# Max subtraction and output bias of an attention block as 128-row matmuls, padded with zero rows

## The chip, the cores and the metric

One NeuronCore of a Trainium2 chip runs the whole program. The metric is the device time of one execution in microseconds, as the median over runs. Beside it stands one profiled execution of the same program, from which all rows below are read.

## The reference

A transformer block: cross-attention and a mixture-of-experts feed-forward layer, each on a normalized input and added to the residual. Inputs are `x` of 4 x 1024 x 256 and a context of 4 x 64 x 192, in float32. Cut to what matters:

```
q = layernorm(x) @ Wq + bq                    # 16 heads of 16 columns
k, v = ctx @ Wk + bk, ctx @ Wv + bv           # 64 keys for each batch entry
attn = softmax(clip(q @ k.T * 16**-0.5, -10000, 10000))
x = x + (attn @ v) @ Wo + bo
...                                           # router: the best 2 of 8 experts
x = x + shared_swiglu(layernorm(x)) + routed_swiglu(layernorm(x))
```

## The kernel before

The 4096 rows of `x` are 32 tiles of 128 rows. Every float32 operand of a matmul is split in a high and a low half of float16, and three products (high-high, high-low, low-high) are added in PSUM. The program has no scheduler: each engine (`pe`, `dve`, `act`, `pool`, `sp`) has its own list of instructions in a fixed order, and semaphores join them.

The first part loads and splits the inputs, normalizes `x`, projects keys, values and queries, and scores rows against keys to find each row's maximum for each head. On GpSimd (`pool`) this part is the constants, which count the semaphore `const_ready` up to `N_CONST`, and then low halves: `normal_low`, `query_low`, `keys`, `values_low`, and the low half of the output weights.

Then come `NU` = 16 attention units of 256 rows of `x`, which go through all engines like a pipeline. This text counts them from 0. In unit `u`:

- TensorE writes `scores(u)`, transposed: 24 matmuls with 32 rows each. Row group `r` (of four) holds two heads in each of the halves, and the four groups write `bank[0]` to `bank[3]`. In units 4 to 11 a 128-row row-score matmul for a late row maximum follows (`late_scores`).
- VectorE clips the four banks in place (`clip`, L1130).
- For each `r`, TensorE runs `weigh(u - 2, r)`, twelve narrow products of probabilities and values with 34 or 32 columns, and then `subtract_max(u, r)`: two matmuls which add minus the row maximum to `bank[r]`. Their stationary operand is `neg_ind`, whose rows pick the two heads of the row group; the moving operand is `m_t`, the transposed maxima, held once for each row group with zero rows between. Both are taken from the 32 rows of group `r`.
- ScalarE takes the exponentials of each bank (`exps`, L902) and casts them to float16 (`cast_p`, L909); GpSimd forms the low halves (L730). A ring of six tiles lies between ScalarE and GpSimd.
- VectorE divides the values of unit `u - 2` by the sums (`normalise`), adds the output of unit `u - 5` to the residual and takes its moments (`rows_of`).
- TensorE ends its unit with `project(u - 4)`: one matmul of 512 columns over 64 rows that writes the bias (`bo_hl`, high half in row 0 and low half in row 32, the others zero), and twelve 128-row matmuls of 256 columns.

All of TensorE's matmuls outside transposes go through the helper `mm`, so they share line L1544 and are told apart by tiles and shapes: `qx,arena` 32-row is the scores, `arena,qx` the row scores, `arena` 32-row the subtraction, `arena` of 34 or 32 columns the value products, `arena` of 256 columns on 128 rows the projection, `arena,ones_h` the bias. Where consecutive groups have the same tiles, as value products and subtractions have, a timeline shows them as one row under the first one's shape.

After the attention come the second normalization, the shared experts, the routing, and the routed experts with gathers and scatters.

Of the kernel before, what the change touches and what calls it, by code (L numbers as in the profile page):

```python
# [5 lines left out]
ALU = mybir.AluOpType  # L6
# [3 lines left out]
F16 = mybir.dt.float16  # L10
I32 = mybir.dt.int32

P = 128
# [4 lines left out]
def build(nc, x, ctx_t, wq, bq, wk, bk, wv, bv, wo, bo, gate_t, w_all, out):  # L18
    B, N, C = x.shape
# [49 lines left out]
    with ExitStack() as ctx:  # L69
# [3 lines left out]
        def sem(name):  # L73
            return ctx.enter_context(nc.semaphore(name))
# [82 lines left out]
        bo_hl = carve([UT, C], F16, P // 2)  # L157
# [5 lines left out]
        k_to = used[0]  # L163
        k_blk = carve([2, B, HF, HH, KV], F16)
        v_blk_h = carve([B, HD // 2, OW], F16)
        v_blk_l = carve([B, HD // 2, 2 * D], F16)
        neg_ind = carve([HF, 2, KV], F16)
# [84 lines left out]
        const_ready = sem("const_ready")  # L252
        k_loaded = sem("k_loaded")
# [106 lines left out]
        N_CONST = 29  # L360
# [226 lines left out]
        def _(pool):  # L587
            pool.memset(ident[:, :], 0.0).then_inc(const_ready, 1)
            pool.memset(head_mask, 1.0).then_inc(const_ready, 1)
            pool.memset(neg_ind, 0.0).then_inc(const_ready, 1)  # L590
# [24 lines left out]
            pool.wait_ge(const_ready, 19)  # L615
# [7 lines left out]
            pool.wait_ge(const_ready, 22)  # L623
# [3 lines left out]
            for r in range(RT):  # L627
                rows = neg_ind[r * RP:(r + 1) * RP]
                pool.wait_ge(const_ready, N_CONST - 6 + r)
                pool.affine_select(out=rows, in_=rows, compare_op=ALU.not_equal, fill=-1.0, base=-2 * r,  # L630
                                   pattern=[[-HH, HF], [-1, 2], [0, KV]],
                                   channel_multiplier=1).then_inc(const_ready, 1)
            for h2 in range(2):
                pool.wait_ge(const_ready, N_CONST - 2 + h2)
                pool.memset(v_blk_h[h2 * KV:(h2 + 1) * KV, :, :, 2 * D + h2:2 * D + h2 + 1], 1.0).then_inc(const_ready, 1)
            def normal_low(n):

                pool.wait_ge(xnh_ready, n + 1)
                pool.tensor_tensor(xn_hl[:, n % 3, :, 1], xn[:, n % 2], xn_hl[:, n % 3, :, 0],  # L639
                                   ALU.subtract).then_inc(xnl_ready, 1)  # L640
# [33 lines left out]
            for n in range(NG):  # L674
                query_low(n)
                if n + 3 < NG:
                    normal_low(n + 3)
                if n < B - 1:
                    keys(0, n + 1)
                if n == 2:  # L680
                    pool.tensor_tensor(k_l, k_f, k_h, ALU.subtract).then_inc(kl_ready, 1)
                if n == 3:
                    keys(1, 0)
                if n == 5:
                    pool.wait_ge(gate_hi, 1)
                    pool.tensor_tensor(gate_hl[:, :, 1], gate_f[:, :, :], gate_hl[:, :, 0],
                                       ALU.subtract).then_inc(gate_split, 1)
                    pool.wait_ge(wo_hi, 1)
                    pool.tensor_tensor(wo_hl[:, 1], wo_f, wo_hl[:, 0], ALU.subtract).then_inc(wo_lo, 1)
                if n == 6:  # L690
                    pool.wait_ge(vh_ready, 1)
                if n in (6, 7):
                    pool.wait_ge(ql_ready, HF * (n + 1))
                    values_low(n - 6)
                    pool.wait_ge(vblk_ready, n - 5)
# [846 lines left out]
        def _(pe):  # L1542
# [124 lines left out]
            def subtract_max(u, r):  # L1667
                pe.wait_ge(mt_copied, u * UC // GC + 1)
                pe.wait_ge(st_clipped, RT * u + r + 1)
                rows = slice(r * RP, (r + 1) * RP)  # L1670
                for hf in range(HF):
                    ins = mm(bank[r][:, bass.ts(hf, UC)], neg_ind[rows, hf].rearrange("p a k -> p (a k)"),
                             m_t[rows, bass.ts(u, UC)], False, True)
# [36 lines left out]
            def project(u):  # L1710
# [8 lines left out]
                mm(bank[6][:, :], ones_h[0:P // 2, :], bo_hl.rearrange("p t c -> p (t c)"), True, False)  # L1719
# [257 lines left out]
```

## Time and profile before

| | us |
|---|---|
| median of 3 runs | 671.09 |
| lowest and highest run | 671.08, 671.54 |
| profiled execution, from its first to its last instruction | 674.0 |
| TensorE busy in it | 600.2 (89%) |
| GpSimd busy in it | 394.7 (59%) |
| VectorE busy in it | 417.2 (62%) |
| ScalarE busy in it | 346.7 (51%) |

The profiled execution is known by its span alone, 674.0 us; it lies 2.9 us above the median of the runs. Its rows give durations; the runs give the time that counts. Busy time of TensorE includes overlapped ends of matmuls. The mean clock granted to TensorE over the span was 0.932, where 1 is 2.4 GHz and 0.5 is 1.2 GHz.

### The profile page before, as it was taken

To read this page: it belongs to the slowest core of one execution; us is meant where nothing else is said; L and a number is where in the kernel's file an instruction comes from. 1 tells how busy PE (TensorE), PEld (TensorE's weight loads), DVE (VectorE), ACT (ScalarE), POOL (GpSimd) and SP (SyncE) were. 2 spreads that over 40 slices of the span, in tenths; PEclk is the share of its full clock that TensorE was granted. 3 is DMA by queue.
4 is the path that set the end of the run, shared out by engine and by line. 5 is a ranking of instruction groups with operands and counts; after the bars stand their busy time and mean duration, and the time that the engine had idled before them with its cause. 6 is when DMAs were issued, how large, how long until landed. Compare 5 with 4: busy or idle time off the path is not lost.

```text
span 674.0 us, 15448 instructions
## 1 busy us (share of the span) xinstructions
PE 600.2 (89%) x5212; PEld 406.8 (60%) x5212; DVE 417.2 (62%) x928; ACT 346.7 (51%) x572; POOL 394.7 (59%) x333
## 2 busy tenths in 40 slices
PE   3698679999998999998879999999999999999990
PEld 1243235565565655554545778787878787878860
DVE  5998775897676854899964444444544544444540
ACT  3988387697678874654454333333333333333330
POOL 6589589888763122431372546666757665657542
PEclk9899865797659999999999999999999999999995
DMA  8443501143226889875556545666665666655532
GB/s 269 87 77 78 143 1 34 32 111 66 33 33 167 198 178 257 279 137 122 130 134 97 112 79 98 96 107 89 105 91 104 97 102 91 109 89 96 100 36 33
DMA packets 121102, 72.44 MB, mean 107 GB/s; under 512 B 91779, under 2 KB 114246, under 8 KB 121030
## 3 DMA queue, kind: packets, MB, share of 16 engines
q1 hardware_dynamic: 101974, 44.01, 29.0%
q0 software_dynamic: 19056, 27.43, 24.5%
q8 instruction: 49, 0.80, 0.5%
q14 instruction: 23, 0.19, 0.1%
HBM read 29.47 MB, written 22.15 MB: 77 GB/s over the span
## 4 chain that ended last, share of the span: by engine, by line
PE 47%; DVE 13%; POOL 12%; issue 8%; SPq 7%; ACT 7%; DMA 4%; POOLq 0%; ACTq 0%; DVEq 0%
PE bank L1544 46%; POOL arena L730 5%; SPq L550 5%; DMA out<-w_stage,map_i 3%; DVE hidden L1434 2%; DVE bank L1442 2%; POOL arena L723 2%; POOL arena L639 2%; PE bank L1910 1%; ACT arena L825 1%; POOL arena L653 1%; POOL qx L646 1%; DVE arena L1406 1%; DVE bank L1130 1%; ACT arena L927 1%
## 5 line engine op out<-in xcount | busy, mean ns | idle before, releaser
L1544 PE MATMUL bank<-arena 128*128 128x34 f16 (+6 forms) x1282 | 135.4, 249 | 30.2 <-DMA arena<-in_bk 7.4
L1544 PE MATMUL bank<-qx,arena 128*128 128x256 f16 (+1 forms) x1584 | 157.8, 289 | 2.3 <-DVE arena L1095 1.0
L754 POOL DMA_INDIRECT out<-w_stage,map_i x71 | 114.2, 1609 | 72.3 <-DMA out<-w_stage,map_i 33.6
L1544 PEld LDWEIGHTS bank<-qx,arena 128*128 (+1 forms) x1584 | 126.2, 101 | 23.9 <-issue 8.1
L1544 PEld LDWEIGHTS bank<-arena 128*128 128x128 f16 (+2 forms) x1282 | 72.7, 106 | 82.4 <-issue 39.7
L1513 DVE TENSOR_TENSOR hidden<-bank,hidden 128x512 f32<-128x512 f32 x71 | 49.1, 691 | 107.8 <-ACT hidden L1027 107.8
L741 POOL DMA_INDIRECT qx<-rows_d,map_i x71 | 75.1, 1057 | 55.9 <-DVE lane_w L1505 30.6
L1027 ACT ACTIVATE hidden<-bank 128x512 f32<-128x512 f32 x71 | 42.5, 598 | 125.6 <-PE bank L1544 125.6
L1544 PE MATMUL bank<-arena,w_stage 128*128 x852 | 104.8, 273 | 1.5 <-ACT w_stage L1033 1.2
L1544 PEld LDWEIGHTS bank<-arena,w_stage 128*128 128x128 f16 x852 | 82.0, 98 | 18.7 <-issue 4.9
L1544 PE MATMUL bank<-qx,w_sh 128*128 128x512 f16 x384 | 89.2, 379 | 4.5 <-DVE hidden L1434 2.7
L730 POOL TENSOR_TENSOR arena<-hidden,arena 128x512 f16<-128x512 f32 x64 | 74.3, 1182 | 20.4 <-ACT arena L909 20.2
L1544 PE MATMUL bank<-arena,qx 128*128 (+1 forms) x316 | 83.5, 388 | 2.9 <-DVE arena L1095 1.3
L708 POOL TENSOR_TENSOR arena<-w_stage,arena 128x1024 f16<-128x1024 f32 x12 | 26.4, 2202 | 87.8 <-ACT arena L895 87.8
L1532 DVE TENSOR_TENSOR w_stage<-hidden,w_stage 128x512 f16<-128x512 f32 x71 | 49.3, 695 | 44.7 <-ACT w_stage L1039 44.6
L1544 PEld LDWEIGHTS bank<-qx,w_sh 128*128 128x128 f16 x384 | 36.7, 98 | 45.1 <-DVE hidden L1434 6.9
L1039 ACT CAST w_stage<-hidden 128x512 f16<-128x512 f32 x71 | 43.9, 619 | 38.6 <-DVE hidden L1513 37.9
L902 ACT ACTIVATE hidden<-bank,arena 128x512 f32<-128x512 f32 x64 | 43.4, 688 | 33.1 <-PE bank L1544 28.8
L1544 PEld LDWEIGHTS bank<-arena,qx 128*128 128x128 f16 x316 | 31.0, 99 | 42.7 <-issue 13.7
L1130 DVE TENSOR_SCALAR bank<-bank 128x512 f32<-128x512 f32 x64 | 40.0, 692 | 21.2 <-PE bank L1544 20.9
L1544 PE MATMUL bank<-w_sh,hidden 128*128 128x256 f16 x384 | 47.0, 272 | 5.8 <-ACT x_sb L1009 5.7
L1544 PEld LDWEIGHTS bank<-w_sh,hidden 128*128 128x128 f16 x384 | 36.5, 98 | 15.4 <-issue 6.5
(194 smaller groups left out, 701.3 us busy)
## 6 DMA issues: line engine op xcount, KB each, us to landing
w_stage<-in_w_all SPq DMA_DIRECT2D x27, 512.0 KB, 3.9
out<-x_sb POOLq DMA_DIRECT2D x16, 512.0 KB, 6.9
x_sb<-in_x SPq DMA_DIRECT2D x8, 512.0 KB, 6.8
rows_d<-arena SPq DMA_DIRECT2D x8, 512.0 KB, 4.0
qx<-rows_d,map_i POOLq DMA_INDIRECT x71, 3.2
qx<-qx SPq DMA_TRANSPOSE x71, 4.0
out<-w_stage,map_i POOLq DMA_INDIRECT x71, 4.0
arena<-arena SPq DMA_TRANSPOSE x56, 2.5
```

Of the source, the lines that this page charges most:

```text
L550: sp.dma_start_transpose(qx[:, :, :, bass.ts(GT * g + t, P)].rearrange("p s h t -> p (s h) t"), x2_hl[g % XB][:, t].rearrange("p a c -> p ...
L708: pool.tensor_tensor(w[:, 1], w_stage[:, q % 4, :], w[:, 0], ALU.subtract).then_inc(w_lo[q % 4], 1)
L730: pool.tensor_tensor(p_l[:, u % PB, r], p_f[:, k % FB], p_h[:, u % PB, r], ALU.subtract).then_inc(pl_ready, 1)
L741: pool.indirect_dma_start(out=gathered(r), out_offset=None, in_=rows_d, in_offset=bass.IndirectOffsetOnAxis(ap=map_i[:, 0, i:i + 1], axis= ...
L754: pool.indirect_dma_start(out=out, out_offset=bass.IndirectOffsetOnAxis(ap=map_i[:, 1, i:i + 1], axis=0), in_=y_sb[:, r], in_offset=None, ...
L902: act.activation(p_f[:, k % FB], bank[r][:, :], ACT.Exp, scale=exp_scale).then_inc(exp_ready, 1)
L1027: act.activation(act_g[:, k % 2], bank[k % 2][:, :], ACT.Silu).then_inc(sp_silu, 1)
L1039: act.copy(h_sp[:, k % 3, 0], h_f[:, k % 2]).then_inc(sp_hh, 1)
L1130: dve.tensor_scalar(bank[r][:, :], bank[r][:, :], CLIP, -CLIP, ALU.min, ALU.max).then_inc(st_clipped, 1)
L1513: dve.tensor_tensor(h_f[:, k % 2], bank[2 + k % 2][:, :], act_g[:, k % 2], ALU.mult).then_inc(sp_h, 1)
L1532: dve.tensor_tensor(h_sp[:, k % 3, 1], h_f[:, k % 2], h_sp[:, k % 3, 0], ALU.subtract).then_inc(sp_hl, 1)
L1544: return pe.matmul(o, a, b, start=first, stop=last, skip_group_check=not check)
```

## The change

The subtraction and the bias get matmuls over all 128 rows. `neg_ind` becomes four matrices of 128 rows, one for each row group, whose rows outside the group are zero; it moves from a place of its own onto that of `k_f`, whose last reader is the low half of the keys. GpSimd therefore fills it later, in `negative_rows`, behind the split of the output weights, with a memset of 1,024 columns and four selects of 256 columns over 128 partitions, where a memset of 256 columns and four selects over 32 partitions were among the constants. TensorE waits for it once (`neg_ready`). `bo_hl` gets 128 rows, of which 126 are zero.

```
-        bo_hl = carve([UT, C], F16, P // 2)
+        bo_hl = carve([UT, C], F16)
...
+        neg_ind = arena[:, k_from:k_from + RT * HF * 2 * KV].rearrange(
+            "p (r h a k) -> p r h a k", r=RT, h=HF, a=2)
...
-        neg_ind = carve([HF, 2, KV], F16)
...
-        N_CONST = 29
+        N_CONST = 24
...
-            pool.memset(neg_ind, 0.0).then_inc(const_ready, 1)
...
-            for r in range(RT):
-                rows = neg_ind[r * RP:(r + 1) * RP]
-                pool.wait_ge(const_ready, N_CONST - 6 + r)
-                pool.affine_select(out=rows, in_=rows, compare_op=ALU.not_equal, fill=-1.0, base=-2 * r,
-                                   pattern=[[-HH, HF], [-1, 2], [0, KV]],
-                                   channel_multiplier=1).then_inc(const_ready, 1)
...
+            def negative_rows():
+
+                pool.wait_ge(kl_ready, 1)
+                pool.wait_ge(kh_ready, 1)
+                pool.memset(neg_ind, 0.0).then_inc(neg_ready, 1)
+                pool.wait_ge(neg_ready, 1)
+                for r in range(RT):
+                    at = neg_ind[:, r]
+                    pool.affine_select(out=at, in_=at, compare_op=ALU.not_equal, fill=-1.0, base=-(RP + 2) * r,
+                                       pattern=[[-HH, HF], [-1, 2], [0, KV]],
+                                       channel_multiplier=1).then_inc(neg_ready, 1)
...
+                if n == 5:
+                    negative_rows()
                 if n == 6:
                     pool.wait_ge(vh_ready, 1)
...
-                rows = slice(r * RP, (r + 1) * RP)
+                if u == 0 and r == 0:
+                    pe.wait_ge(neg_ready, RT + 1)
                 for hf in range(HF):
-                    ins = mm(bank[r][:, bass.ts(hf, UC)], neg_ind[rows, hf].rearrange("p a k -> p (a k)"),
-                             m_t[rows, bass.ts(u, UC)], False, True)
+                    ins = mm(bank[r][:, bass.ts(hf, UC)], neg_ind[:, r, hf].rearrange("p a k -> p (a k)"),
+                             m_t[:, bass.ts(u, UC)], False, True)
...
-                mm(bank[6][:, :], ones_h[0:P // 2, :], bo_hl.rearrange("p t c -> p (t c)"), True, False)
+                mm(bank[6][:, :], ones_h[:, :], bo_hl.rearrange("p t c -> p (t c)"), True, False)
```

## Rows read from the trace of the kernel before

**Rows 1.** The page: span, granted clock in 40 slices, chain by line.

```profile
span 674.0 us, 15448 instructions
...
PEclk9899865797659999999999999999999999999995
...
PE bank L1544 46%; POOL arena L730 5%; SPq L550 5%; DMA out<-w_stage,map_i 3%; DVE hidden L1434 2%; DVE bank L1442 2%; POOL arena L723 2%; POOL arena L639 2%; PE bank L1910 1%; ACT arena L825 1%; POOL arena L653 1%; POOL qx L646 1%; DVE arena L1406 1%; DVE bank L1130 1%; ACT arena L927 1%
```

**Rows 2.** Stretches from clip to clip: length, busy (instructions) by engine, clock, DMA.

```profile
94.23:102.89 8.66, 6.01 (x87) 3.27 (x88) 3.62 (x9) 7.71 (x12) 8.66 (x9) 0.50 0.01 2
...
109.61:118.21 8.60, 8.60 (x96) 4.70 (x96) 4.22 (x10) 7.09 (x12) 8.31 (x8) 0.54 0.17 33
118.21:125.05 6.84, 6.27 (x107) 4.14 (x106) 6.74 (x16) 5.33 (x9) 4.86 (x5) 1.00 0.20 41
...
133.29:139.40 6.11, 6.11 (x95) 3.83 (x96) 5.69 (x15) 4.55 (x8) 3.49 (x5) 0.89 0.27 48
139.40:145.30 5.90, 5.61 (x94) 3.62 (x93) 5.68 (x15) 5.33 (x10) 5.61 (x6) 1.00 0.40 112
...
166.15:175.34 9.19, 8.40 (x100) 4.80 (x100) 5.08 (x14) 5.33 (x9) 8.13 (x8) 0.64 0.25 30
...
183.05:191.30 8.25, 7.77 (x96) 4.44 (x96) 7.49 (x29) 5.33 (x9) 5.90 (x6) 0.67 0.16 32
...
118.21:191.30 73.09, 68.87 (x944) 41.91 (x944) 58.82 (x155) 53.33 (x90) 58.52 (x52) 0.80 0.28 59
```

**Rows 3.** TensorE's timeline, at half clock and at full clock.

```profile
109.55 0.61 PE L1544 MATMUL bank<-arena,qx 128*128 128x512 f16 x1
109.94 4.05 PE L1544 MATMUL bank<-arena 128*128 128x34 f16 x56
113.93 0.60 PE L1544 MATMUL bank<-arena,ones_h 64*128 64x512 f16 x1
114.46 2.74 PE L1544 MATMUL bank<-arena 128*128 128x256 f16 x12
...
142.70 0.39 PE L1544 MATMUL bank<-arena,ones_h 64*128 64x512 f16 x1
143.02 1.48 PE L1544 MATMUL bank<-arena 128*128 128x256 f16 x12
...
145.34 0.38 PE L1544 MATMUL bank<-arena,qx 128*128 128x512 f16 x1
145.55 1.11 PE L1544 MATMUL bank<-arena 128*128 128x34 f16 x16
```

**Rows 4.** ScalarE's timeline: exponentials at half clock and at full clock.

```profile
107.31 0.69 ACT L902 ACTIVATE hidden<-bank,arena 128x512 f32<-128x512 f32 x1 [0.30 <-PE bank L1544]
...
140.66 2.84 ACT L902 ACTIVATE hidden<-bank,arena 128x512 f32<-128x512 f32 x4 [0.48 <-PE bank L1544]
```

**Rows 5.** Stretches on either side of a fall of the clock, as rows 2.

```profile
152.00:155.00 3.00, 2.96 (x47) 1.81 (x48) 2.96 (x6) 2.46 (x4) 3.00 (x4) 1.00 0.59 168
155.20:158.40 3.20, 3.20 (x35) 1.92 (x32) 1.75 (x7) 2.67 (x6) 2.92 (x4) 0.50 0.41 82
```

**Rows 6.** VectorE's timeline: the first clips of two units.

```profile
139.40 2.49 DVE L1130 TENSOR_SCALAR bank<-bank 128x512 f32<-128x512 f32 x4 [0.32 <-PE bank L1544]
...
191.30 1.29 DVE L1130 TENSOR_SCALAR bank<-bank 128x512 f32<-128x512 f32 x2 [0.24 <-PE bank L1544]
```

**Rows 7.** GpSimd: its waits from 105 to 198 us, then its timeline.

```profile
POOL arena L730 <- ACT arena L909: 18.3, 12, 3.4
...
7.47 2.09 POOL L630 TENSOR_SCALAR_AFFINE_SELECT arena<-arena 32x256 f16<-32x256 f16 x4
...
15.06 2.12 POOL L639 TENSOR_TENSOR arena<-arena 128x1024 f16<-128x1024 f32 x1 [4.93 <-ACT arena L831]
...
69.87 2.31 POOL L646 TENSOR_TENSOR qx<-arena,qx 128x512 f16<-128x512 f32 x2 [1.97 <-ACT qx L851]
...
79.08 1.16 POOL L646 TENSOR_TENSOR qx<-arena,qx 128x512 f16<-128x512 f32 x1 [5.61 <-ACT qx L851]
```

In a stretch's row the busy times stand in the order TensorE's matmuls (PE), its weight loads (PEld), VectorE (DVE), ScalarE (ACT), GpSimd (POOL); then the granted clock, the share of the DMA engines, and GB/s. In a timeline's row stand the start, the length, engine, line, operation, tiles and shape, the count, and in brackets the idle time before the first and what ended it.

More of the change, by code:

```diff
@@ L163, in build @@
         k_to = used[0]
+        neg_ind = arena[:, k_from:k_from + RT * HF * 2 * KV].rearrange(
+            "p (r h a k) -> p r h a k", r=RT, h=HF, a=2)
+        assert RT * HF * 2 * KV <= 2 * HF * BK
         k_blk = carve([2, B, HF, HH, KV], F16)
@@ L252, in build @@
         const_ready = sem("const_ready")
+        neg_ready = sem("neg_ready")
         k_loaded = sem("k_loaded")
@@ L614, in _ @@
                       allow_small_or_imprecise_dtypes=True).then_inc(const_ready, 1)
-            pool.wait_ge(const_ready, 19)
+            pool.wait_ge(const_ready, 18)
             pool.affine_select(out=tri[:, :], in_=tri[:, :], compare_op=ALU.is_gt, fill=0.0, base=0,
@@ L622, in _ @@
                                pattern=[[-D, HH]], channel_multiplier=1).then_inc(const_ready, 1)
-            pool.wait_ge(const_ready, 22)
+            pool.wait_ge(const_ready, 21)
             pool.affine_select(out=head_mask, in_=head_mask, compare_op=ALU.is_ge, fill=0.0, base=D - 1,
                                pattern=[[D, HH]], channel_multiplier=-1).then_inc(const_ready, 1)
-            for r in range(RT):
-                rows = neg_ind[r * RP:(r + 1) * RP]
-                pool.wait_ge(const_ready, N_CONST - 6 + r)
-                pool.affine_select(out=rows, in_=rows, compare_op=ALU.not_equal, fill=-1.0, base=-2 * r,
-                                   pattern=[[-HH, HF], [-1, 2], [0, KV]],
-                                   channel_multiplier=1).then_inc(const_ready, 1)
             for h2 in range(2):
```

## The prediction

> **What bounds the kernel now.** The page comes first: its slices of granted clock [rows 1] stand at full speed in the last three quarters of the span and drop only in the first third. That third holds the inputs and the sixteen attention units, the only part that the change touches. Next I cut the trace into attention units, from the first clip of one unit to the first clip of the next [rows 2], because each unit does the same work and its length can be compared with the busy time of each engine. The reader is to see two kinds of unit there. Where the clock is granted in full (the unit from 139.40), it lasts 5.90 us and VectorE and GpSimd are nearly full. Where the mean clock is 0.54 (unit 4, from 109.61) the unit lasts 8.60 us, TensorE is busy for all of it, and VectorE idles half of the time. Units 5 to 14 together take 73.09 us at a mean clock of 0.80. The wait list agrees: in this stretch GpSimd waits 18.3 us in 12 pieces for ScalarE's casts [rows 7], and these come behind exponentials that wait for TensorE [rows 4]. Before unit 4 it is different: the unit from 94.23 is one in which GpSimd is busy 8.66 of 8.66 us, so TensorE isn't the bound there. So: units 4 and later are set by TensorE at its lower level, 1.2 GHz, and by VectorE and GpSimd when it is at 2.4 GHz.
>
> Last I read TensorE's and ScalarE's timelines of one unit at either level [rows 3, 4], for the price of a change between 32-, 64- and 128-row matmuls, and two stretches around a fall of the clock [rows 5].
>
> **The change, part by part.**
>
> *Columns streamed.* Eight subtractions of 256 columns a unit and the bias of 512 columns keep their columns and get more rows. Rows 3 price columns alone: a 128-row matmul of 512 columns is followed by the next after 0.21 us at the full clock (145.34 to 145.55) and 0.39 us at half (109.55 to 109.94). The bias has 64 rows and the same 512 columns and is itself recorded at 0.39 us, as the 128-row one is (0.38). So more rows cost nothing in streaming; the upper bound, a weight load left in the open, is rival 4.
>
> *Changes of row shape.* The 64-row bias is followed by the 128-row projection after 0.32 us at the full clock and 0.53 us at half, where the columns account for 0.21 and 0.39: a change of shape costs 0.11 and 0.14 us [rows 3]. The subtraction gives a second price. ScalarE's exponentials follow one another at TensorE's pace: at the full clock four take 2.84 us, (2.84 - 0.69) / 3 = 0.72 us a step; at half a step is 0.69 + 0.30 idle = 0.99 us [rows 4]. A step holds two subtractions of 256 columns (0.21 or 0.39 us), twelve narrow value products and two changes; 0.51 or 0.60 us are left for the last two items, so a change costs at most 0.25 or 0.30 us. The bias is the nearer row, being a single change with no products beside it. A unit has eleven changes: into and out of the scores, into and out of four subtractions, and out of the bias. Afterwards the scores alone have 32 rows and two are left. Nine at 0.12 us are 1.1 us a unit, at either level roughly; the bounds are 1.0 (0.11 each) and 2.2 (0.25 each).
>
> *What 1.1 us is worth.* In a unit at the full clock nearly nothing: the unit from 133.29 lasts 6.11 us and VectorE idled 0.32 us before the next clip [rows 6], so VectorE itself needs 5.79 us, and GpSimd 5.61 us [rows 2]. At half clock a unit gets 1.1 us shorter.
>
> *The clock.* This is the larger term, and the trace shows it only indirectly. From 152 to 155 us the clock was full, and the engine ran narrow value products with 32-row subtractions between them; then it fell, and the next stretch, the 128-row projection, was granted half [rows 5]. Unit 4 ends with such a projection (from 114.46), and unit 5 behind it ran at 1.00 [rows 2, 3]. So falls come behind the subtractions and rises behind the projection. Recorded busy time doesn't tell the levels apart (8.60 of 8.60 us in unit 4 at 0.54). I read this as: a 32-row matmul that runs alone does less to hold the clock than one on all rows. The subtractions would then do as much as other matmuls, in a shorter unit. [...] I take the full clock from unit 5 on. The bounds: no change of level at all (rival 1), and full level from unit 4 on.
>
> The Trainium skill can be read otherwise: by "TensorE: Matmul & The Clock Gate", Part 1, What's actually happening, the gate follows how busy the array has been of late. Taken as recorded busy time, that makes the engine less busy after the change, and the clock would not gain; this is rival 2. The trace speaks for rows instead, by unit 4.
>
> *The sum.* Unit 5 stays at 6.84 us, for VectorE is busy 6.74 of it (it splits a weight there). Units 6 to 11 go to VectorE's 5.79 us: 34.74. Units 12 and 13 have no late maximum; VectorE needs 5.08 us in unit 12 and GpSimd's 5.61 us is next: 11.22. Unit 14 ends with a chain of small VectorE operations for the second normalization and idles only 0.24 us [rows 6]: 8.25 - 0.24 = 8.01. Together 60.81 against 73.09: 12.3 us. Unit 4 is still granted half and loses nine changes: 1.1 us. The last unit's four exponentials, at half clock too, save three steps of 0.30 us: 0.9 us. That makes 14.3 us. Once the stall on TensorE is gone, VectorE is late next, then GpSimd.
>
> *The subtraction's weights on GpSimd.* Four selects of 256 columns leave the start (2.09 us) together with one memset; they lie ahead of 4.93 us of idle time [rows 7], so this gains nothing. Five instructions come in after the split of the output weights: four selects at 0.52 us a step, and a memset of 1,024 columns, at most four select steps; 2.1 to 4.2 us in all. Behind them on GpSimd's queue are the queries' low half (69.87), the values' low half and the last queries (79.08). These idled 1.97 and 5.61 us before, so up to 7.6 us are covered; without that cover the attention would start up to 4.2 us later. TensorE waits for these weights once, at the first subtraction of unit 0; begun at 67.9 us, where the idle time begins, they are done by 72.1, and unit 0 comes behind the row at 79.08. If a select over 128 partitions cost four times one over 32, it would be 4 x 2.1 + 2.1 = 10.4 us, at most 2.8 over the cover. I take nothing.
>
> *After the attention* the chain runs through the SP queue's transposes (5% of the span) and then TensorE [rows 1]; both hang on the attention's end, and nothing there starts at a fixed time, so I take the gain to reach the end in full. On its own span: 674.0 - 14.3 = 659.7 us. That span is 2.9 us above the median of the runs, so for the median 671.1 - 14.3 = **656.8 us**.
>
> **The rivals.**
>
> 1. *The clock stays as it was and only the changes of shape go.* For it: no row shows a padded subtraction. Units 4, 6 and 10 to 13, which TensorE fills, lose 1.1 us each (6.6), units 7, 8, 9 and 14 their idle 0.32, 0.1, 0.1 and 0.24, the last unit 0.9: 8.3 us, **662.8 us**.
> 2. *The clock falls for good.* The engine, less busy, is granted half in all of units 4 to 14. Unit 4's 8.60 less 1.1 is 7.5 us; units 12 and 13 lack the row scores, 7.1; unit 14 keeps VectorE's 8.0: 8 x 7.5 + 14.2 + 8.0 = 82.2 against 81.7 now, less 0.9 at the end: **670.7 us**, no change. For it: a shorter record of busy time. Against it: unit 4 was busy throughout and still at half.
> 3. *Part of the gain is lost behind the attention*, in the SP queue's transposes and weight loads. Half lost gives **664 us**. Against it: these are issued in the order in which the attention delivers.
> 4. *Slower: a 128-row weight load can't run ahead.* A 32-row matmul leaves three row groups free, in which the next weights may load; padded, each of the eight subtractions would show its load, about 0.11 us by the gap behind the bias if that gap is a load and not a change of shape, and no change would be saved: 0.9 us a unit on top of 5.90, twelve units: +10.6, **681.7 us**. It decides once the loads cost more than the 1.1 us of changes removed. Against it: the twelve 128-row projections load new weights each and take 1.48 us at full clock, 0.12 us for 256 columns [rows 3], with no gap to hold a load.
>
> The Trainium skill warns of padding from another side: "TensorE: Matmul & The Clock Gate", Why this matters for your kernels, has small-row matmuls put into distinct row groups so that they run at once. Padding gives that up. By this rule three of four pairs, 0.21 us each, would be lost per unit, some 10 us in sixteen units, and the sum would be a gain of 4 us, 667 us. The trace doesn't bear it out for the subtractions: they stand 0.72 us apart, with 128-row value products between them.
>
> **How the numbers follow.** The forecast has 0.62, rivals 1 to 4 in turn 0.20, 0.05, 0.08 and 0.05. The forecast's own range is 653 to 660: the changes at 0.11 to 0.25 (1 us in unit 4), unit 4 at full clock (2 us more), or one or two units falling back (2 us each). The range for 8 in 10 takes in rival 1 and most of rival 3: 652 to 666 us. A measurement of this kernel can tell 0.2%, 1.3 us, from no change. Faster by more: the forecast and rivals 1 and 3, 0.90; within: 0.05; slower: 0.05.
>
> **What would show it.** Right: a granted clock of 1.00 from about 117 us to the end of the attention; units 6 to 11 at 5.8 us with VectorE full; 0.21 us from the bias to the projection; GpSimd's wait for the casts down from 18.3 to about 4 us; the first feed-forward matmul some 14 us earlier. Half clock in units 10 to 13 with units of 6.5 us would show rival 1; a gap of 0.1 us or more ahead of each subtraction rival 4. It is wrong if units stay near 7 us at the full clock, or if the SP queue's transposes don't move with the attention's end.

## The result, and the profile after

The changed kernel takes 667.0 us, the median of 20 runs (662.6 to 671.0), against 671.09 us for the kernel before (20 runs, 667.0 to 674.3). The ratio is 0.9941, with a 95% interval of 0.9920 to 0.9962: faster by 0.6%, or 4 us. The forecast was 656.8 us with a range from 652 to 666, so the size was wrong: less than a third of the gain came. The ratios of the table below are of undisturbed executions alone: that of e2 leaves out its four longest of 11, the profiled one among them, and that of e5 its longest of 12.

The profiled execution of the changed kernel has a span of 668.1 us, 5.9 less than the one of before. Its page gives the span and the granted clock in 40 slices:

```profile
span 668.1 us, 15449 instructions
...
PEclk9999987999879998998999999999999999999996
```

The clock did most of what was forecast. Where it stood at 5 to 7 tenths before [rows 1], it now drops to 7 and 8; it is 1.00 in units 5 to 11 and 14, and 0.86 and 0.93 in units 12 and 13. The stretches from clip to clip show where this helped and where it did not (columns as in the rows of before; units 3, 4, 5, 6, 8, 12, 13, 14, and then units 5 to 14 together):

```profile
99.94:112.49 12.55, 4.31 (x93) 3.26 (x93) 12.25 (x11) 6.05 (x10) 11.54 (x10) 0.77 0.19 33
112.49:118.47 5.98, 5.15 (x82) 4.00 (x83) 4.20 (x11) 4.34 (x8) 1.01 (x1) 0.71 0.12 26
118.47:126.32 7.85, 5.88 (x107) 4.47 (x106) 7.75 (x15) 6.09 (x11) 7.85 (x8) 1.00 0.19 36
126.32:132.01 5.69, 4.62 (x81) 3.57 (x81) 5.59 (x15) 4.44 (x8) 4.70 (x5) 1.00 0.23 46
137.72:143.42 5.70, 5.24 (x94) 4.11 (x94) 5.60 (x15) 5.10 (x10) 5.62 (x6) 1.00 0.50 141
160.54:169.69 9.15, 6.37 (x100) 4.57 (x100) 5.10 (x15) 5.77 (x11) 9.15 (x9) 0.86 0.22 45
169.69:175.72 6.03, 5.07 (x97) 3.99 (x98) 5.41 (x15) 4.50 (x8) 3.40 (x4) 0.93 0.23 46
175.72:183.65 7.93, 5.40 (x105) 4.21 (x104) 7.42 (x29) 5.76 (x11) 7.52 (x8) 1.00 0.16 33
118.47:183.65 65.18, 53.57 (x953) 41.48 (x952) 59.27 (x155) 52.05 (x92) 60.77 (x55) 0.97 0.30 67
```

Units 6 to 11 last 5.69 to 5.71 us at the full clock (forecast 5.79), with TensorE busy for some 5 us of it. The mean clock over units 5 to 14 is 0.97 instead of 0.80, and the stretch is 65.18 instead of 73.09 us [rows 2]. But three things stand against that in this profile.

**Unit 3 is 12.55 us long**; in the kernel before it was 6.72 (102.89 to 109.61). TensorE works for 4.31 us of it. VectorE counts as busy for nearly all of it, 8.47 us with one instruction: the low half of weight block 0 (`split_lo`, L1200). Here are VectorE's and then GpSimd's timelines of that unit:

```profile
104.10 8.47 DVE L1200 TENSOR_TENSOR w_sh<-w_stage,w_sh 128x1024 f16<-128x1024 f32 x1
112.49 0.69 DVE L1140 TENSOR_SCALAR bank<-bank 128x512 f32<-128x512 f32 x1
```

```profile
103.81 2.12 POOL L718 TENSOR_TENSOR w_sh<-w_stage,w_sh 128x1024 f16<-128x1024 f32 x1
105.89 3.37 POOL L740 TENSOR_TENSOR arena<-hidden,arena 128x512 f16<-128x512 f32 x3
109.22 1.15 POOL L733 TENSOR_TENSOR arena<-arena 128x512 f16<-128x512 f32 x1
110.33 1.15 POOL L740 TENSOR_TENSOR arena<-hidden,arena 128x512 f16<-128x512 f32 x1
117.46 1.16 POOL L740 TENSOR_TENSOR arena<-hidden,arena 128x512 f16<-128x512 f32 x1 [5.97 <-ACT arena L919]
```

The split is recorded from 104.10 to 112.57. GpSimd's operations follow one another without a gap from 103.81 to 111.48, and the split ends 1.09 us behind the last of them. That is just under the 1.21 us which the same operation takes by itself. So VectorE waited for six operations of GpSimd, and with it the clips, TensorE, ScalarE and in the end GpSimd (5.97 us idle).

In the kernel before this split took 1.69 us. Its lines, VectorE's and then GpSimd's:

```profile
107.85 1.69 DVE L1190 TENSOR_TENSOR w_sh<-w_stage,w_sh 128x1024 f16<-128x1024 f32 x1
```

```profile
106.34 2.12 POOL L708 TENSOR_TENSOR w_sh<-w_stage,w_sh 128x1024 f16<-128x1024 f32 x1
108.58 4.20 POOL L730 TENSOR_TENSOR arena<-hidden,arena 128x512 f16<-128x512 f32 x3
```

It too came while GpSimd's operation on the weights ran, and it too ended 1.09 us behind the operation for which it had waited (109.54 against 108.45). Here that was only one: GpSimd's next operation came 0.13 us later, with ScalarE's cast, and the first of its three took 1.98 us instead of 1.15, as the split was in front of it.

**Unit 12 is 9.15 us long**, as before (9.19), although the clock was full when it began. TensorE's timeline shows why:

```profile
165.87 0.40 PE L1601 MATMUL bank<-ident,arena 128*128 128x128 f16 x4 [2.31 <-POOL arena L711]
166.10 0.38 PE L1554 MATMUL bank<-arena,ones_h 128*128 128x512 f16 x1
166.32 1.94 PE L1554 MATMUL bank<-arena 128*128 128x256 f16 x12
```

The last transposes of the maxima wait 2.31 us for GpSimd's late clip (`clip_late`, L711), which stands in GpSimd's queue behind splits of probabilities:

```profile
164.75 1.06 POOL L711 TENSOR_SCALAR arena<-arena 128x256 f16<-128x256 f32 x1
```

GpSimd is busy for 9.15 of 9.15 us. Behind this wait the clock falls, for the projection takes 1.94 us where it takes 1.47 at full clock.

**The shared experts.** From the start of their first 512-column matmul (tiles `qx,w_sh`) to the start of the last it takes 152.72 us, from 199.44 to 352.16. Before it took 148.64 us, from 207.59 to 356.23. So 8.15 us arrive there and 4.07 leave.

The sum by span, against the kernel before: -2.5 ahead of the first clip, -0.5 in units 0 to 2, +5.8 in unit 3, -2.6 in unit 4, -7.9 in units 5 to 14, -0.5 from there to the shared experts, +4.1 in them, -1.8 behind: -5.9 us. The 2.5 us ahead of the first clip are scatter: the first clip comes at 80.75 us in the profile of the kernel before, and at 78.33 in that of e4 below, which is the kernel before with one wait of GpSimd in unit 3.

Of the forecast's smaller signs, the first is the gap behind the bias, here in TensorE's timeline of a unit at full clock:

```profile
146.65 0.38 PE L1554 MATMUL bank<-arena,ones_h 128*128 128x512 f16 x1 [0.21 <-DVE x_sb L1180]
146.86 1.47 PE L1554 MATMUL bank<-arena 128*128 128x256 f16 x12
```

The projection follows after 0.21 us, as 128-row matmuls of that width follow each other. GpSimd's wait for the casts, from the list of waits from 105 to 198 us (total, times, longest), fell from 18.3 us in 12 pieces [rows 7] to 13.0 in 5, of which the hold-up in unit 3 alone makes 6.0:

```profile
POOL arena L740 <- ACT arena L919: 13.0, 5, 6.0
```

The weights of the subtraction cost GpSimd 2.5 us ahead of an idle time, in its timeline, and nothing waits for them:

```profile
67.16 0.95 POOL L636 MEMSET arena<- 128x1024 f16 x1
68.26 1.54 POOL L640 TENSOR_SCALAR_AFFINE_SELECT arena<-arena 128x256 f16<-128x256 f16 x4
70.87 2.32 POOL L654 TENSOR_TENSOR qx<-arena,qx 128x512 f16<-128x512 f32 x2 [1.07 <-ACT qx L861]
```

### The profile page after: what moved, and what is told of

Its sections match the earlier page's. It is cut to its first block, busy times and chain, and to the rows that moved or that the text cites. A ratio compares the mean times of both kernels' runs of the same rounds, so it can differ in the third digit from the quotient of the medians.

```text
span 668.1 us, 15449 instructions
## 1 busy us (share of the span) xinstructions
PE 579.2 (87%) x5212; PEld 407.9 (61%) x5212; DVE 425.0 (64%) x928; ACT 344.2 (52%) x572; POOL 392.9 (59%) x333
## 4 chain that ended last, share of the span: by engine, by line
PE 43%; DVE 18%; POOL 12%; issue 11%; DMA 9%; ACT 4%; SPq 2%; POOLq 0%; ACTq 0%; DVEq 0%
PE bank L1554 42%; DMA out<-w_stage,map_i 7%; POOL arena L740 6%; POOL arena L733 2%; DVE bank L1452 2%; DVE arena L1068 2%; POOL out L764 1%; DVE hidden L1444 1%; DVE arena L1105 1%; SPq L553 1%; DVE bank L1140 1%; DMA qx<-arena 1%; PE bank L1921 1%; POOL qx L751 1%; POOL arena L647 1%
## 5 line engine op out<-in xcount | busy, mean ns | idle before, releaser
L1554 PE MATMUL bank<-qx,arena 128*128 128x256 f16 (+1 forms) x1584 | 154.4, 278 | 3.1 <-DVE arena L1105 1.1
L1554 PE MATMUL bank<-arena 128*128 128x34 f16 (+5 forms) x1282 | 116.1, 233 | 38.9 <-DVE bank L1140 16.7
L1554 PEld LDWEIGHTS bank<-arena 128*128 128x128 f16 (+1 forms) x1282 | 73.3, 102 | 72.3 <-issue 35.9
L1554 PE MATMUL bank<-qx,w_sh 128*128 128x512 f16 x384 | 92.5, 390 | 3.4 <-ACT qx L925 1.7
L912 ACT ACTIVATE hidden<-bank,arena 128x512 f32<-128x512 f32 x64 | 40.4, 688 | 29.6 <-PE bank L1554 25.7
L1554 PE MATMUL bank<-w_sh,hidden 128*128 128x256 f16 x384 | 48.5, 278 | 5.0 <-ACT x_sb L1019 4.8
```

Source lines behind the costliest of these rows:

```text
L912: act.activation(p_f[:, k % FB], bank[r][:, :], ACT.Exp, scale=exp_scale).then_inc(exp_ready, 1)
L1554: return pe.matmul(o, a, b, start=first, stop=last, skip_group_check=not check)
```

## The experiments

Theory: the padding holds the clock as forecast, and the missing gain went into two places where VectorE or TensorE comes to wait for GpSimd. Rivals: these hold-ups are chance or are waited for later anyway; or it is the changes of row shape, not the rows, that move the clock. Times in us; the ratio is to the kernel before in the same comparison, with its 95% interval. Units are from the profiles.

| run | median (runs) | before | ratio | unit 3 | unit 12 | units 5 to 14 |
|---|---|---|---|---|---|---|
| changed kernel | 667.0 (20) | 671.1 | 0.994 [0.992, 0.996] | 12.55 | 9.15 | 65.2 |
| e1 wait in unit 3 | 661.6 (6) | 671.0 | 0.988 [0.984, 0.992] | 5.54 | 9.67 | 67.8 |
| e2 later transposes | 665.9 (11) | 671.0 | 0.988 [0.983, 0.992] | 12.14 | 5.70 | 62.3 |
| e3 both ("mended") | 658.5 (6) | 671.0 | 0.983 [0.979, 0.986] | 5.04 | 5.71 | 64.5 |
| e4 before + wait | 671.6 (12) | 671.0 | 1.002 [1.000, 1.004] | 6.72 | 10.73 | 73.9 |
| e5 shapes back | 665.8 (12) | 671.6 | 0.990 [0.987, 0.994] | 6.87 | 5.94 | 64.1 |
| e6 64 rows | 664.2 (6) | 671.6 | 0.990 [0.986, 0.994] | 6.73 | 5.80 | 63.0 |
| e7 zero rows | 672.3 (12) | 671.6 | 1.001 [0.998, 1.004] | 8.01 | 6.54 | 67.4 |
| e8 small operations | 661.6 (4) | 671.6 | 0.987 [0.981, 0.992] | 5.55 | 5.71 | 64.1 |
| e9 GpSimd's split in unit 4 | 659.2 (5) | 673.3 | 0.980 [0.976, 0.983] | 5.50 | 5.71 | 64.5 |
| e10 the same in unit 5 | 662.2 (4) | 673.3 | 0.986 [0.982, 0.990] | 5.55 | 5.71 | 64.2 |
| e11 changed again | 668.1 (12) | 673.3 | 0.993 [0.990, 0.996] | 12.77 | 8.04 | 64.0 |
| e12 bias at 64 rows | 659.1 (6) | 673.3 | 0.981 [0.978, 0.985] | 6.06 | 5.81 | 63.7 |
| e13 blocks swapped | 667.9 (3) | 672.7 | 0.990 [0.987, 0.994] | 12.50 | 8.05 | 64.8 |
| e14 small one in unit 3 | 668.0 (3) | 672.7 | 0.993 [0.990, 0.995] | 12.50 | 8.05 | 64.7 |
| e15 before + two moves | 670.7 (12) | 673.6 | 0.997 [0.995, 1.000] | 6.72 | 7.46 | 67.1 |

The runs of e2 lie between 656.4 and 670.7 us.

### The two losses: e1 to e4

```
                 if u == 3:
+                    pool.wait_ge(w_lo[0], 1)       # e1, e3, e4
                     low_weight(1)
...
+                    if u == 13 and r == 1:         # e2, e3
+                        max_t(NG - 1)
-                if u == 12:
-                    max_t(NG - 1)
```

> The changed kernel, with one wait added: in unit 3 GpSimd starts its low half of weight block 1 only after VectorE's split of block 0 has ended. Theory A (the split is held up by GpSimd operations that follow each other without a gap: 8.47 us in the changed kernel, 1.69 us before the change): the split takes about 1.2 us, unit 3 is about 6 to 7 us long instead of 12.55, TensorE's 7.7 us of idle time there and the fall of the clock behind it go, and the kernel is 4 to 6 us faster than the changed one, 661 to 663 us. Rival B (the 8.47 us is chance, or the time is waited for later anyway): the unit is shorter but the first matmul of the feed-forward part is not earlier, and the time stays at 667 us within 1 us. Rival C (GpSimd, now held up by the wait, is late for its own splits of the probabilities): a new wait of TensorE for GpSimd of 1 to 2 us in units 4 and 5, and 665 to 668 us.

> The changed kernel, with the last row-maximum transposes on TensorE (the ones that wait for GpSimd's clip of the raw maxima) moved from the end of unit 12 to the middle of unit 13. Theory A (unit 12 is 9.15 us long because TensorE waits 2.31 us for that clip and the clock falls behind the wait): unit 12 is 5.7 to 6.2 us long, no fall of the clock at 167 us, and the kernel is about 3 us faster than the changed one, 664 us. Rival B (the wait only moves, since GpSimd is late in unit 13 too, or VectorE's copy of the maxima is late for unit 14): units 12 to 14 together keep about 23 us and the time stays at 667 us within 1 us.

> Both edits of the two runs before: GpSimd's wait in unit 3 and the later transposes of the maxima. If the two losses are separate and nothing behind the attention units takes them back, the gains add: 7 to 9 us faster than the changed kernel, 658 to 660 us, which is near what the change was forecast to give. If the part behind the units takes it back (its transfers and the routing are bound by something else), the units end 8 us earlier but the time is above 663 us.

> Control: the kernel before the change, with GpSimd's wait in unit 3 alone. There the split took 1.69 us where the second one took 1.21 us, so the wait has at most 0.5 us to give if the held-up split is what the change brought with it: 671 us within 1 us. If the wait helps the kernel before by as much as the changed one (3 us or more), the held-up split is no part of the change's missing gain, but a cost that both kernels have in some of their executions.

With the wait, the split takes 1.21 us, unit 3 goes from 12.55 to 5.54 us, and the median of the changed kernel goes from 667.0 to 661.6: theory A of e1. With the later transposes unit 12 goes to 5.70 us with the clock at 1.00; the median moves by 1.1 us (by 2.4 without the four longest), where 3 were expected, over runs that scatter by 14 us. Two of its eleven runs, 656.4 and 656.6 us, are as fast as the best of e3; whether the split got in early there no profile shows. Both edits together give 658.5 us, 3.0 less than the wait alone; the two intervals overlap, so that the second loss is worth some 3 us is an estimate from medians and profiles. Two stretches of the profile with both, units 3 and 7:

```profile
100.61:105.65 5.04, 3.61 (x82) 2.77 (x83) 4.99 (x10) 3.58 (x7) 3.58 (x4) 0.84 0.14 30
124.68:134.01 9.33, 6.62 (x95) 4.80 (x96) 5.68 (x15) 6.24 (x11) 9.33 (x9) 0.82 0.32 62
```

Unit 7 shows what is late next. TensorE waits 2.48 us for the transposes of the attention's output, which the program starts only when GpSimd has made their low half. GpSimd is busy for 9.33 of 9.33 us. The wait does nothing to the kernel before (e4): there the split had waited for one operation only.

### Moving GpSimd's operation instead: e9, e10, e15

```
-                if u == 3:
+                if u == 4:                         # e9, e15; u == 5 in e10
                     low_weight(1)
```

with the later transposes of e2; e15 is the kernel before with both moves.

> The kernel with the later transposes of the maxima, without GpSimd's wait, and with GpSimd's own low half of weight block 1 moved from the start of its unit 3 to the start of its unit 4. In the two profiles in which VectorE's split of block 0 took 8.47 and 7.80 us it had started while this GpSimd operation (1024 columns, 2.1 us) ran; in units 5 and 8 to 10 VectorE's operations of the same kind met only GpSimd's 512-column ones and got in after the one in progress. Theory A (the long hold-up needs GpSimd's operation on the weights in front of it): the split of unit 3 takes 1.2 to 2.3 us, unit 3 is 5 to 7 us long, and the time is that of the mended kernel, 657 to 661 us, without any wait. Rival B (any stretch of GpSimd without gaps does it when it comes in that phase of the work): the split takes 4 us or more again and the time is 664 to 666 us, as with the later transposes alone.

> The same with GpSimd's low half of block 1 at the start of its unit 5, where VectorE has its second split (block 2). Theory A: the first split takes 1.2 to 2.3 us; the second one, if it starts while GpSimd's operation on the weights runs, is the one that is held up now, for 4 us or more, and unit 5 is 10 us or longer. Rival B: the first split is held up as before, the second one takes 1.2 to 2.3 us as in all profiles so far.

> Control: the kernel before the change with the two moves of the fastest variant (GpSimd's low half of block 1 in unit 4, the last transposes of the maxima in unit 13), 32-row subtractions and 64-row bias kept. If the padding is what makes the moves worth anything (the hold-up in unit 3 and the wait in unit 12 come up only at full clock), the time is that of the kernel before within 2 us. If the moves are worth 8 us by themselves, as they are behind the padding, this kernel takes 663 to 665 us, and the padding's own share is the 4 to 6 us that the changed kernel shows.

One instruction of GpSimd a unit later does what the wait did: 659.2 us, a ratio of 0.980, or 14 us less than before. VectorE's and GpSimd's timelines of unit 3 in e9:

```profile
104.33 1.22 DVE L1200 TENSOR_TENSOR w_sh<-w_stage,w_sh 128x1024 f16<-128x1024 f32 x1
```

```profile
102.98 1.14 POOL L740 TENSOR_TENSOR arena<-hidden,arena 128x512 f16<-128x512 f32 x1
104.81 2.88 POOL L740 TENSOR_TENSOR arena<-hidden,arena 128x512 f16<-128x512 f32 x2 [0.69 <-ACT arena L919]
```

GpSimd now idles for 0.69 us, waiting for ScalarE, when the split comes, and the split slips in. So this run doesn't tell whether GpSimd's operation on the weights has to stand in front. In e10, where that operation meets the second split, the split took 2.87 us, not 4 or more: it got in behind the one operation. That half of theory A fell. A backlog alone isn't it either: GpSimd's next operation there (119.46) had had its cast since 116.43, and the split still ran ahead of it. In e15 the two moves give the kernel before 2 to 3 us (0.3 to 3.6 by the interval); behind the padding they give about 9 (659.2 against 668.1 for e11 in the same comparison). Most of their worth, then, lies in taking away what the padding brought.

### The changed kernel again: e11

> The changed kernel, as it is, once more, for a second profile and a comparison on this chip. If its three losses belong to the kernel: VectorE's split of block 0 again takes 7 us or more, unit 12 is again about 9 us long, and the feed-forward part again takes some 152 us between its first and last shared matmul (148.64 in the kernel before). What does not return is chance of one execution. Time 665 to 668 us.

Two of the three losses came back, the second one smaller, without a fall of the clock. Units 3 and 12 of the second profile:

```profile
99.89:112.66 12.77, 4.51 (x93) 3.36 (x93) 12.26 (x10) 6.17 (x10) 11.76 (x10) 0.77 0.18 32
160.75:168.79 8.04, 5.25 (x101) 4.15 (x100) 5.08 (x14) 5.76 (x11) 8.04 (x8) 1.00 0.25 51
```

The shared experts took 148.64 us (198.52 to 347.16), exactly what they took before. The 4 us lost there in the first profile are thus no fixed cost of the change. In the other profiles of kernels with the padding they take 148.3 to 155.1 us.

### What the hold-up hangs on: e8, e13, e14

```
+                if u in (8, 9, 10):                # e8; in e14 ahead of split_lo(0)
...
+                    dve.tensor_tensor(probe, ones_f[:, 0:P // 2], ones_f[:, P // 2:P], ALU.add)
...
                 if u == 3:                         # e13
+                    split_lo(2)
+                if u == 5:
                     split_lo(0)
-                if u == 5:
-                    split_lo(2)
```

> The mended kernel with one small operation of VectorE added in each of units 8, 9 and 10: the sum of two 128x64 tiles in SBUF, written to a tile that nothing reads. In these units GpSimd's operations follow each other without a gap, and VectorE's other operations there have at most one operand in SBUF that they read. Theory A (an operation of VectorE that reads two SBUF operands has to wait for a gap of GpSimd's): each one takes several us instead of about 0.1 us, its unit is 8 us or longer instead of 5.70, and the kernel is 5 to 15 us slower than the mended one. Rival B (the held-up split was a clash of the two engines over the same staging tile, or chance): the added operations take 0.1 to 0.3 us, the units stay under 6 us and the time within 1 us of the mended kernel.

> The changed kernel with VectorE's two splits exchanged: block 2 in unit 3, block 0 in unit 5; GpSimd and all else as it is. If the long hold-up belongs to the place (unit 3, where GpSimd has a backlog behind its own operation on the weights), the split of unit 3 takes 7 us or more again, whichever block it is, and the time is 665 to 669 us. If it belongs to the block (its addresses), the split of unit 3 takes 1.2 to 3.3 us and that of unit 5 4 us or more.

> The changed kernel with a small operation of VectorE on two operands in SBUF (128x64, the one of the earlier run) put directly ahead of the split of block 0 in unit 3. If the hold-up belongs to the place, the small operation is the one held up, for 5 to 7 us, and the split behind it takes about 1.2 us. If a short operation slips in where a long one cannot, the small one takes 0.1 to 2.2 us and the split behind it is held up for what is left of GpSimd's stretch, 4 to 6 us. If the small one gets in and the split behind it too, in under 2.5 us, the hold-up hangs on the exact moment at which the operation comes, and the kernel is some 5 us faster than the changed one.

In units 8 to 10, e8's operations of 64 columns were held up, but only until the end of the one operation of GpSimd that ran: 0.46 to 0.50 us each, units of 6.07 to 6.13 us. Both theories missed this. In unit 3 (e14) the same small operation took 7.40 us, and the split behind it 1.21:

```profile
104.25 7.40 DVE L1230 TENSOR_TENSOR arena<-arena 128x64 f32<-128x64 f32 x1
111.57 1.21 DVE L1202 TENSOR_TENSOR w_sh<-w_stage,w_sh 128x1024 f16<-128x1024 f32 x1
```

It ended 0.09 us behind GpSimd's last operation (111.56). In e13 the split of the other block came at 107.65, with GpSimd's operation on the weights over, and still waited to the end of the same stretch:

```profile
107.65 4.94 DVE L1200 TENSOR_TENSOR w_sh<-w_stage,w_sh 128x1024 f16<-128x1024 f32 x1 [3.41 <-ACT w_sh L905]
```

So neither the block, nor the length of VectorE's operation, nor GpSimd's operation on the weights running at that moment decides it. All five profiles of padded kernels in which GpSimd's operation on the weights stands in unit 3 without a wait have the hold-up there (the changed kernel twice, e2, e13, e14), to the end of GpSimd's stretch. Why VectorE gets in behind the first operation elsewhere, and not there, stays open.

The Trainium skill, "SBUF — State Buffer", Who interferes with whom, says that an operation of VectorE with two inputs in SBUF and one of GpSimd that reads SBUF exclude each other, and that the later one waits for the whole of the earlier. The traces agree for one operation (e8), and for the other direction: the changed kernel's split in unit 5, which came at 124.18, ended 1.09 us behind the operation of GpSimd that was running, and GpSimd's next one (from 125.26) took 2.15 us instead of 1.16. For six operations in a row the measurement, 8.47 us, decides.

### Rows or changes of shape: e5, e6, e7, e12

The first two and the last are edits of the mended kernel (e3); e7 is one of the kernel before with both of e3's edits.

```
+                o = (r + 1) % RT                                            # e5, behind each pair
+                rows = slice(o * RP, (o + 1) * RP)
+                ins = mm(bank[r][:, 0:2], neg_ind[rows, r, 0].rearrange("p a k -> p (a k)"),
+                         m_t[rows, u * UC:u * UC + 2], False, True)
...
+                    rows = slice(r // 2 * 2 * RP, r // 2 * 2 * RP + 2 * RP)  # e6, for both operands
...
+                if r > 0:                                                   # e7
+                    mm(bank[4][:, :], zero_w, m_t[:, 0:GC], False, False)
...
-                mm(bank[6][:, :], ones_h[:, :], bo_hl.rearrange("p t c -> p (t c)"), True, False)
+                mm(bank[6][:, :], ones_h[0:P // 2, :],                      # e12
+                   bo_hl[0:P // 2].rearrange("p t c -> p (t c)"), True, False)
```

> The kernel with both waits mended (the run of both edits before), plus one matmul of zeros, 32 rows by 2 columns, behind each pair of subtraction matmuls: TensorE again goes from 128-row to 32-row work and back eight times a unit, while the 256-column subtractions keep their 128 rows. Result unchanged, since zeros are added. Theory A (the clock follows the rows that the long matmuls use): the granted clock stays at 1.00 over units 8 to 11 as in the mended kernel, the units are about 5.9 us instead of 5.70 (what a unit of the kernel before took at full clock), and the time is 660 to 662 us. Rival B (the gaps of the shape changes are what made the clock fall): the clock is near 0.77 to 0.85 over the same units, which are 6.5 to 7.5 us long, and the time is 666 to 671 us.

> The mended kernel with the subtraction over 64 rows (the half of the array in which the group's 32 rows lie) instead of 128: half the rows, and the shape changes are back as well. Theory A (rows): something between the kernel before and the mended one in the units, which at full clock are 5.9 us long; with a clock of 0.9 on the mean the units 5 to 11 take 6.2 to 6.6 us each and the time is 661 to 667 us. Rival B (only the shape changes count): as bad as 32 rows, units of 6.5 to 7.5 us and 666 to 671 us. A result as good as that of the mended kernel (658 to 660 us) would say that 64 rows suffice and that the shape changes cost nothing.

> The kernel before the change (subtractions over 32 rows, bias over 64, all shape changes in place) with both waits mended, and with three matmuls of zero weights over 128 rows and 512 columns added to each unit among the value products; they add zeros to TensorE's first bank of the projection, which the bias matmul of the projection clears afterwards, so the result is unchanged. They cost 0.65 us of TensorE a unit at full clock. Theory A (the clock follows the work done with all rows, of whatever use it is): the clock stays at 1.00 over most of units 5 to 13, the units take 5.9 to 6.5 us, and the kernel, although it does more work, takes 660 to 666 us. Rival B (shape changes, or the share of the padded subtraction itself): the clock falls as often as before the change, the units are 0.7 to 1.3 us longer than before, and the time is 672 to 682 us.

> The mended kernel with the bias matmul back to 64 rows, the subtraction at 128 rows: the half of the change that has one 512-column matmul and two shape changes a unit taken back. Theory A (the subtraction's 2048 columns a unit decide, the bias has 512): the clock stays at 1.00 in units 8 to 11, the units take 5.7 to 5.85 us, and the time is 658.5 to 661 us. Rival B (the bias matmul, which starts a projection behind a wait, is needed too): the clock falls in some of the units and the time is 662 us or more.

One late unit of each, in the order e5, e6, e7, e12 (unit 9, in e12 unit 10):

```profile
142.91:148.86 5.95, 5.75 (x99) 3.99 (x99) 5.68 (x14) 5.33 (x10) 5.62 (x7) 1.00 0.53 137
```

```profile
143.99:149.80 5.81, 5.60 (x94) 3.81 (x94) 5.68 (x15) 5.34 (x10) 5.62 (x7) 1.00 0.54 140
```

```profile
142.58:149.13 6.55, 6.29 (x98) 4.01 (x98) 5.69 (x15) 5.33 (x10) 5.62 (x6) 1.00 0.56 123
```

```profile
144.54:150.34 5.80, 5.39 (x94) 4.11 (x94) 5.68 (x14) 5.09 (x11) 5.62 (x6) 1.00 0.57 138
```

The clock is 1.00 in all four. In e5, e6 and e7 it is 1.00 in every one of units 7 to 14. In the three profiles with 32-row subtractions and nothing added (the kernel before, e4, e15) it is 0.77 or less in three or four of units 7 to 12, and e15 has the two moves, too. With the changes of shape back (e5), by four small matmuls a unit, the late units take 5.95 instead of 5.70 us. With 32-row subtractions and other work of 128 rows beside them (e7) they take 6.55, which is the 5.90 of a full-clock unit before [rows 2] and the 0.65 us of the added matmuls. So in the late units it is work on more rows that holds the clock, whatever it is for, and the changes of shape cost 0.25 us a unit, the matmuls that make them included.

The times, though, are not those expected: 665.8 for e5 (expected 660 to 662) and 672.3 for e7 (660 to 666). Units 3 and 4 show a part of why. In e5 they are as slow as before, and so in e6 (unit 4: 8.47 us, 0.54); in the mended kernel unit 4 runs at full clock. That is 4.2 us of e5's profile against e3's; another 5.0 stand in the shared experts (155.1 against 150.1 us), which scatter. Unit 4 of e5, then of e3:

```profile
108.05:116.68 8.63, 8.63 (x99) 4.96 (x100) 4.21 (x9) 7.14 (x12) 8.63 (x8) 0.53 0.09 18
```

```profile
105.65:111.95 6.30, 5.01 (x95) 4.05 (x94) 4.21 (x10) 5.87 (x11) 6.14 (x5) 1.00 0.10 21
```

In both the clock had fallen late in unit 2, near 99 us. In e3 it was back at 1.00 near 102 us; e5, with all rows in its subtractions too, did not get it back before the end of unit 4. So rows alone do not settle the early units; what does is open. e7 pays its added work in all sixteen units and gains the clock in the late ones, which comes to nothing on balance. The padding of the bias (e12) is worth 0.1 us a unit and nothing that the median shows.

## Why the prediction missed

- *The clock.* Right for units 5 to 11, by the reason given (e5 to e7 against e15). Rival 1 (clock unchanged) and rival 2 (half for good) fall by the rows: units 6 to 11 ran at 1.00. TensorE is less busy at the full clock (5.24 of 5.70 us) than in unit 4 before (8.60 of 8.60 at 0.54). So the reading of recorded busy time that the prediction drew from the Trainium skill ("TensorE: Matmul & The Clock Gate", Part 1, What's actually happening) is not borne out.
- *Units 6 to 11* at VectorE's 5.79 us: 34.74 forecast, 34.22 measured. *Unit 14*: 8.01 against 7.93. *Changes of shape* at 0.11 us for the bias: 0.11 (0.32 less 0.21).
- *"Units 12 and 13 ... GpSimd's 5.61 us is next: 11.22."* Failed: 15.18 in the first profile, 14.07 in the second. GpSimd was behind with its splits when unit 12 began, and TensorE waits for its late clip. The 5.61 us was what GpSimd needs in a unit without the clip and with no arrears; the prediction's own row of unit 12 [rows 2] had GpSimd busy for 8.13 us with eight operations, where the unit's own are six.
- *"Unit 5 stays at 6.84."* 7.85: the split met GpSimd there too (2.22 us).
- *"Unit 4 is still granted half and loses nine changes: 1.1 us"*, and nothing for unit 3, which the sum left out: this is the step that cost most, as unit 3 went from 6.72 to 12.55 us. Units 3 and 4 together were 15.32 us and became 18.53 (18.86 in e11) instead of 14.2; without the hold-up they are 11.3 (e3) and 11.1 (e9). The 8.66 of 8.66 us of GpSimd in unit 2 [rows 2] was read as "TensorE isn't the bound there", without asking what else shares the time with a GpSimd that has no gap.
- *"VectorE is late next, then GpSimd."* The order was wrong. In e12 GpSimd is busy for 63.07 of the 63.66 us of units 5 to 14 and VectorE for 58.94. The forecast of 60.81 for them, made of each unit's fullest engine, lay below that: GpSimd carries work over from one unit to the next, and the sum gave it no arrears.
- *"I take the gain to reach the end in full."* It held as far as runs can tell: in e9 units 3 to 14 take 75.58 us against 88.41 before, 12.8 less, and the median is 14 less; the shared experts' 4 us didn't come again in e9 and e11. Rival 3 is not what took the gain.
- *Rival 4*, exposed weight loads: the units shrank to 5.70 us, which leaves no room for them.
- *Row groups that could run at once.* The Trainium skill has small-row matmuls put into distinct row groups for this ("TensorE: Matmul & The Clock Gate", Why this matters for your kernels). The prediction worked out 667 us from it, and 667.0 came, but by chance: e3 and e9 keep the padding and gain 12.5 and 14 us.

By span, the forecast's 14.3 us stand against 5.9: units 3 and 4 lost 3.2 us where 1.1 was to be gained, and units 5 to 14 gained 7.9 of 12.3. The mechanism on TensorE's side was right, and most of the gain is there, but only once GpSimd's split of a weight block and the late transposes are moved: e9 gains 14 us, of which the moves by themselves give 2 to 3 (e15). That this total meets the forecast's 14.3 is partly luck, for the terms don't: in e9 units 3 and 4 give 4.2 us and units 5 to 14 8.6. As it stood, the change kept 4 us of them and paid 5.4 in unit 3 (e1) and some 3 in unit 12 (e3 against e1) to an engine that it hadn't touched.

## What to carry to other kernels

When one engine's stall goes, don't only ask which engine is fullest in each unit; add up the next engine's work over the whole stretch, with what it is behind by, and list every operation elsewhere that needs that engine to pause. An operation of VectorE on two SBUF operands can be held up for as long as GpSimd doesn't pause: put it where GpSimd waits for somebody, or move GpSimd's long operation. And a padded matmul may pay through the granted clock alone, so look for that first in the slices of the clock, and test it by giving back the rows and the shape separately.

## What the runs showed of the hardware

- An operation of VectorE with two SBUF operands, 64 or 1024 columns alike, waited for up to six successive operations of GpSimd (7.40 and 8.47 us), and in other units for one only (0.46 us, 2.22 us). It ended 1.08 to 1.09 us (1024 columns) or 0.09 us (64 columns) behind the last operation for which it had waited, and the profile counts the whole wait as busy.
- The same work with subtractions of 64 rows (5.81 us a unit) and 128 rows with the changes of shape put back (5.95) held a clock of 1.00 in the late units; in units 3 and 4 both were at 0.50 to 0.54.
- Executions of one kernel differ by 7 to 8 us (667.0 to 674.3 before; 662.6 to 671.0 after), those of e2 by 14, so a loss seen in one profile, as the 4 us in the shared experts, has to be seen again before it is explained.
